# Shortening VectorE's path in a fused graph-convolution and mixture-of-experts kernel

### Which function is being tuned?

```python
def reference(x, src, dst, ...):                 # x 6250 x 256, 100000 edges sorted by dst
    # graph layer on the normalised rows
    h = _layernorm(x)
    summed = segment_sum(h[src], dst, 6250); deg = segment_sum(1, dst, 6250)
    out = concat([h, summed / max(deg, 1)]) @ weight          # 512 x 256
    x = x + out / norm(out) + bias
    # mixture of 8 experts, one per token, capacity 977
    h = _layernorm(x)
    probs = softmax(h @ gate_w + gate_b); idx = argmax(probs); prb = probs[idx]
    pos = running count of tokens with the same idx; kept = pos <= capacity
    y = (relu(h @ w1[idx] + b1[idx]) @ w2[idx] + b2[idx]) * prb * kept
    return x + nan_to_num(y)
```

### Which lines change?

Block numbers of the quads are packed, four to a 32-bit word, so that TensorE and VectorE load two words for a trip instead of eight values and unpack them by shifts and masks. The copies of gather indices and of the row to be sent go to ScalarE, as do the bias times the gate and the Newton step of the first norm. The routing takes 5 rounds instead of 9. In VectorE's trip `choose` and `finish_row` now stand in one interleaved chain with `new_row`, behind `select_quad(t, 3)`; TensorE's `down` waits for `count_read` where it waited for `row_ready`. ScalarE prepares a node block at the end of the trip before. TensorE's plan is not touched.

```diff
+        def take_blocks(eng, words, to):
+            for i, word in enumerate(words):
+                for h in range(4):
+                    eng.reg_alu(to[4 * i + h], word, (0, 6, 16, 22)[h], ALU.logical_shift_right)
+                    eng.reg_alu(to[4 * i + h], to[4 * i + h], 63, ALU.bitwise_and)
...
-                if j == 0:
-                    pool.wait_ge(idx_ready, t * QS + (k + 1))
+                if j == 0 and k % 2 == 0:
+                    pool.wait_ge(idx_ready, t * 2 + (k // 2 + 1))
...
+            def gather_rows(t, half):
+                act.activation(idx[:, half * 2 * TQ:(half + 1) * 2 * TQ].rearrange("p (q j) -> p q j", j=TQ),
+                               src_t[:, ds(t * QS + half * 2, 2), :], ACT.Copy).then_inc(idx_ready, 1)
...
+            def out_bias(c):
+                act.wait_ge(ys_in, 32 * c)
+                act.activation(b2_b[:, :], b2_b[:, :], ACT.Identity, scale=ys[:, C_GATE:C_GATE + 1]
+                               ).then_inc(bias_ready, 1)
...
             def exponent(t):
                 act.wait_ge(logit_ready, t + 1)
-                act.activation(g8[:, 1, :], g8[:, 0, :], ACT.Exp, bias=sm[:, 16:17],
-                               accum_out=sm[:, 17:18]).then_inc(exp_ready, 1)
+                act.activation(g8[:, 1, :], g8[:, 0, :], ACT.Exp, scale=-1.0, bias=sm[:, 16:17],
+                               accum_out=sm[:, 17:18])
+                if not isinstance(t, int):
+                    act.wait_ge(disp_out, 16 * t)
+                act.activation(sent[:, :], row[:, :], ACT.Copy).then_inc(exp_ready, 1)
...
             def row_norm(t):
                 act.wait_ge(z_ready, t + 1)
                 act.activation(hid_t[:, KD:2 * KD, :], ps_a[:, 0:KD, :], ACT.Square,
                                accum_out=sm[:, 0:1])
                 act.drain()
-                rsqrt_start(sm[:, 2:3], sm[:, 0:1], sm[:, 1:2]).then_inc(norm_ready, 1)
+                rsqrt_start(sm[:, 2:3], sm[:, 0:1], sm[:, 1:2])
+                act.drain()
+                act.activation(sm[:, 3:4], sm[:, 0:1], ACT.Identity, scale=sm[:, 2:3])
+                act.drain()
+                act.activation(sm[:, 4:5], sm[:, 3:4], ACT.Identity, scale=sm[:, 2:3])
+                act.drain()
+                act.activation(sm[:, 5:6], sm[:, 4:5], ACT.Identity, scale=-0.5, bias=half3[:, :])
+                act.drain()
+                act.activation(sm[:, 6:7], sm[:, 5:6], ACT.Identity, scale=sm[:, 2:3]).then_inc(norm_ready, 1)
...
+            def trip(t, chunk=True, next_known=None):
                 c = chunks(t)
-                act.load([blk], ntab[0:1, ds(t, 1)])
                 act.wait_ge(xl_ps, t + 1)
                 act.activation(cat_t[:, 0:KD, :], ps_a[:, 0:KD, :], ACT.Copy).then_inc(xlt_ready, 1)
-                prepare_node(t, act.snap(blk, min_val=0, max_val=NB - 2))
+                gather_rows(t, 1)
                 if chunk:
                     chunk_rows(c)
                     act.load(code, ctab[0:1, ds(t, 1), :])
...
                 if chunk:
                     act.wait_ge(xc_ps, c)
                     act.activation(xc_t, ps_t[:, 0:KD, :], ACT.Copy).then_inc(xct_ready, 1)
+                    out_bias(c)
                 exponent(t)
                 row_norm(t)
                 if chunk:
-                    hidden(c, e)
+                    hidden(c, 0)
+                act.wait_ge(count_ps, t + 1)
+                gather_rows(t + 1, 0)
+                if chunk:
+                    hidden(c, 1)
+                    relus(c, e)
                 next_row(t)
-
-            with act.Fori(0, C0) as t:
+                prepare_node(t + 1, next_known)
...
                 def load_quads():
 
-                    pe.load(next_regs, qtab[0:1, ds(t * QS + QS, QS), :])
+                    pe.load(words, qwords[0:1, ds((t + 1) * (QS // 2), QS // 2)])
 
                 def turn_quads():
-                    for now, then in zip(regs, next_regs):
-                        pe.reg_mov(now, then)
+                    take_blocks(pe, words, regs)
...
-                                pe.wait_ge(row_ready, t + 1)
+                                pe.wait_ge(count_read, t + 1)
...
-            def quad_rows(q, k):
-
-                dve.tensor_copy(idx[:, k * TQ:(k + 1) * TQ], src_t[:, ds(q, 1), :]).then_inc(idx_ready, 1)
...
-                    dve.tensor_tensor(seen[:, :], ps_b[:, D + EX:D + 2 * EX], seen[:, :], ALU.add)
+                    dve.tensor_tensor(seen[:, :], ps_b[:, D + EX:D + 2 * EX], seen[:, :], ALU.add
+                                      ).then_inc(count_read, 1)
 
                 def s2():
                     dve.tensor_reduce(sm[:, 22:23], g8[:, 6, :], AX, ALU.max)
+                    dve.wait_ge(exp_ready, t + 1)
+                    dve.reciprocal(sent[:, C_GATE:C_GATE + 1], sm[:, 17:18])
 
...
+            def new_row(t, known):
+
+                def s0():
+                    dve.wait_ge(norm_ready, t + 1)
+                    dve.wait_ge(exp_ready, t + 1)
+                    dve.wait_ge(x1_out, 16 * (t + 1))
+                    dve.scalar_tensor_tensor(out=row[:, 0:D], in0=ps_a[:, 0:KD, :].rearrange("p k d -> p (k d)"),
+                                             scalar=sm[:, 6:7], in1=xb[:, :],
+                                             op0=ALU.mult, op1=ALU.add).then_inc(xb_free, 1)
+                    dve.tensor_copy(row[:, C_NODE:C_NODE + 1], node_id[:, ds(known, 1)])
+
+                def s1():
+                    dve.tensor_tensor(row[:, 0:D], row[:, 0:D], gb_sb[:, :], ALU.add).then_inc(x1_ready, 1)
+
+                def s2():
+                    dve.bn_stats(bn[:, :], row[:, 0:D])
+
+                def s3():
+                    dve.bn_aggr(sm[:, 8:10], bn[:, :]).then_inc(var2_ready, 1)
+
+                def s4():
+                    dve.tensor_scalar(sm[:, 10:11], sm[:, 9:10], EPS, None, ALU.add)
+
+                return [s0, s1, s2, s3, s4]
...
             def normalise_row(t):
+                dve.drain()
...
-            def send_copy(t):
-
-                def copy():
-                    if not isinstance(t, int):
-                        dve.wait_ge(disp_out, 16 * t)
-                    dve.tensor_copy(sent[:, :], row[:, :])
-
-                return [nothing, copy]
-
             def route(t):
 
                 def s0():
                     dve.wait_ge(logit_ps, t + 1)
-                    dve.tensor_tensor(g8[:, 0, :], ps_b[:, D + 2 * EX:D + 3 * EX], gateb_sb[:, :], ALU.add)
+                    dve.scalar_tensor_tensor(out=g8[:, 0, :], in0=ps_b[:, D + 2 * EX:D + 3 * EX], scalar=-1.0,
+                                             in1=gateb_sb[:, :], op0=ALU.mult, op1=ALU.subtract)
 
                 def s1():
-                    dve.tensor_reduce(sm[:, 16:17], g8[:, 0, :], AX, ALU.max, negate=True).then_inc(logit_ready, 1)
+                    dve.tensor_reduce(sm[:, 16:17], g8[:, 0, :], AX, ALU.min).then_inc(logit_ready, 1)
 
                 def s2():
-                    dve.wait_ge(exp_ready, t + 1)
-                    dve.reciprocal(sm[:, 18:19], sm[:, 17:18])
+                    dve.scalar_tensor_tensor(out=g8[:, 3, :], in0=g8[:, 0, :], scalar=sm[:, 16:17],
+                                             in1=rev9[:, :], op0=ALU.is_equal, op1=ALU.mult)
 
                 def s3():
-                    dve.tensor_scalar(g8[:, 2, :], g8[:, 1, :], sm[:, 18:19], None, ALU.mult)
+                    dve.tensor_reduce(sm[:, 25:26], g8[:, 3, :], AX, ALU.max)
 
                 def s4():
-                    dve.tensor_reduce(sent[:, C_GATE:C_GATE + 1], g8[:, 2, :], AX, ALU.max)
-
-                def s5():
-                    dve.scalar_tensor_tensor(out=g8[:, 3, :], in0=g8[:, 2, :], scalar=sent[:, C_GATE:C_GATE + 1],
-                                             in1=rev9[:, :], op0=ALU.is_equal, op1=ALU.mult)
-
-                def s6():
-                    dve.tensor_reduce(sm[:, 25:26], g8[:, 3, :], AX, ALU.max)
-
-                def s7():
+                    dve.tensor_scalar(hot[:, :], rev9[:, :], sm[:, 25:26], valid[:, ds(t, 1)],
+                                      ALU.is_equal, ALU.mult).then_inc(hot_ready, 1)
                     dve.tensor_scalar(sm[:, 19:20], sm[:, 25:26], valid[:, ds(t, 1)], None, ALU.mult)
 
-                def s8():
-                    dve.tensor_scalar(hot[:, :], rev9[:, :], sm[:, 19:20], None, ALU.is_equal).then_inc(hot_ready, 1)
-
-                return [s0, s1, s2, s3, s4, s5, s6, s7, s8]
+                return [s0, s1, s2, s3, s4]
...
-                    dve.wait_ge(ys_in, 32 * c)
-                    dve.tensor_tensor(y[:, :], ps_b[:, 0:D], b2_b[:, :], ALU.add).then_inc(y_read, 1)
-
-                def s1():
-                    dve.tensor_scalar(y[:, :], y[:, :], ys[:, C_GATE:C_GATE + 1], None, ALU.mult)
-
+                    dve.wait_ge(bias_ready, c)
+                    dve.scalar_tensor_tensor(out=y[:, :], in0=ps_b[:, 0:D], scalar=ys[:, C_GATE:C_GATE + 1],
```

(154 more changed lines are left out.)

7 lines of the change are left out of this document (2 added, 5 removed).

### What did one profiled run look like?

The page is one execution under the profiler, slowest core; times in us unless marked ns, Lnnn a source line. Parts: engine busy times, 40 slices in busy tenths (PEclk is TensorE's granted clock), DMA queues, the critical chain, the costliest instruction groups (busy, mean ns, idle before and its releaser), DMA issues.

```text
span 1401.3 us, 29269 instructions
## 1 busy us (share of the span) xinstructions
PE 1123.6 (80%) x4989; PEld 822.9 (59%) x4990; DVE 868.7 (62%) x3856; ACT 464.6 (33%) x1360; POOL 910.9 (65%) x931
## 2 busy tenths in 40 slices
PE   1076666798989898888889898989888898987786
PEld 1054555566666666666666666666666666654454
DVE  8645454566666666666666666666666666765443
ACT  3511111233333333333333333333333333334333
POOL 3166666777777777777777777777777777741101
PEclk9989787899999999999999999999999999999999
DMA  7686877644443444444443434343434434421111
GB/s 246 202 268 200 234 227 204 182 117 130 120 132 116 136 119 133 116 128 119 117 123 110 123 111 122 109 128 110 118 113 117 120 109 121 113 80 43 46 39 35
DMA packets 113601, 183.38 MB, mean 131 GB/s; under 512 B 21419, under 2 KB 84448, under 8 KB 113584
## 3 DMA queue, kind: packets, MB, share of 16 engines
q0 software_dynamic: 43328, 109.52, 27.4%
q1 hardware_dynamic: 70256, 73.69, 17.6%
HBM read 155.29 MB, written 35.83 MB: 136 GB/s over the span
## 4 chain that ended last, share of the span: by engine, by line
DVE 28%; PE 27%; DVEq 22%; issue 17%; DMA 3%; ACT 2%; SPq 0%; ACTq 0%; POOLq 0%; POOL 0%
PE ps_q L726 13%; DVEq L1301 8%; PE ps_h L792 6%; DVE sel L1037 6%; PE ps_t L800 3%; PE ps_a L783 2%; DVEq L894 2%; DMA b_b<-in_L_ffn_b 2%; DVE acc L1046 2%; PE ps_b L811 2%; DVEq L1108 2%; DVEq L1037 1%; DVE row L1150 1%; DVEq L1064 1%; DMA out<-ys,node_i 1%
## 5 line engine op out<-in xcount | busy, mean ns | idle before, releaser
L461 POOL DMA_INDIRECT ring<-xn_d,idx x784 | 791.6, 1010 | 319.0 <-issue 159.3
L726 PE MATMUL ps_q<-ring,sel 128*128 128x257 f32 x1952 | 581.9, 405 | 155.5 <-DVE sel L1037 128.5
L726 PEld LDWEIGHTS ps_q<-ring,sel 128*128 128x128 f32 x1952 | 347.2, 195 | 295.2 <-issue 233.2
L1037 DVE SCALAR_TENSOR_TENSOR sel<-lane,block,dst_t 128x512 f32<-128x512 bf16 x245 | 184.3, 752 | 125.8 <-issue 77.4
L811 PE MATMUL ps_b<-w_sb,hid_t 128*128 x832 | 213.8, 385 | 16.2 <-ACT hid_t L626 16.2
L1046 DVE TENSOR_TENSOR acc<-acc,ps_q 128x257 f32 x245 | 103.4, 422 | 184.8 <-issue 161.6
L792 PE MATMUL ps_h<-w_sb,hid_t 128*128 x416 | 199.6, 607 | 6.2 <-ACT hid_t L594 6.2
L811 PEld LDWEIGHTS ps_b<-w_sb,hid_t 128*128 128x128 f32 x832 | 153.5, 190 | 49.0 <-issue 30.1
L621 ACT ACTIVATE hid<-ps_h 128x512 f32<-128x512 f32 x104 | 62.1, 597 | 190.3 <-PE ps_h L792 190.3
L626 ACT ACTIVATE hid_t<-ps_t,b_t 128x128 f32<-128x128 f32 x416 | 113.2, 383 | 31.7 <-PE ps_t L800 31.7
L783 PE MATMUL ps_a<-gw_sb,cat_t 128*128 128x256 f32 x416 | 116.8, 408 | 3.2 <-ACT cat_t L589 3.2
(11 more groups left out here) (194 smaller groups left out, 1224.3 us busy)
## 6 DMA issues: line engine op xcount, KB each, us to landing
w_sb<-in_L_ffn_w SPq DMA_DIRECT2D x32, 512.0 KB, 10.7
ring<-xn_d,idx POOLq DMA_INDIRECT x784, 2.9
disp_d<-hid SPq DMA_DIRECT2D x8, 1040.0 KB, 8.3
xs<-disp_d SPq DMA_DIRECT2D x53, 130.0 KB
ys<-disp_d SPq DMA_DIRECT2D x53, 130.0 KB
b_b<-in_L_ffn_b SPq DMA_DIRECT2D x53, 128.0 KB
xb<-in_x SPq DMA_DIRECT2D x51, 128.0 KB
out<-row SPq DMA_DIRECT2D x51, 128.0 KB
```

Of the source, the lines that this page charges most:

```text
L461: pool.indirect_dma_start(ring[:, (k % 2) * TQ + j, 0:D], None, xn_d[:, :], bass.IndirectOffsetOnAxis(ap=idx[:, k * TQ + j:k * TQ + j + 1] ...
L726: mm = pe.matmul(ps[:, 0:AW], sel[:, s, j, :], ring[:, (k % 2) * TQ + j, 0:AW], start=(j == 0), stop=(j == TQ - 1), skip_group_check=True)
L1037: dve.scalar_tensor_tensor(out=sel[:, s, :, :], in0=lane[:, :].rearrange("p (j m) -> p j m", j=1).to_broadcast((P, TQ, P)), scalar=block0[ ...
```

### What were the times without the change?

| | |
|---|---|
| time, median of 3 (lowest to highest) | 1399.7 us (1396.71 to 1404.33) |
| profiled execution | 1403.11 us, span 1401.3 us |
| PE (TensorE matmul) busy | 1123.6 us, 80% |
| POOL (GpSimd) busy | 910.9 us, 65% |
| DVE (VectorE) busy | 868.7 us, 62% |
| ACT (ScalarE) busy | 464.6 us, 33% |
| chain that ended last | DVE 28%, PE 27%, DVEq 22%, issue 17% |
| TensorE's granted clock, 400 to 1200 us | 1.00 of full speed |

### Did it help?

Slower: a run takes 11.4% more time than it did.

The changed kernel takes 1561.76 us (median of 8, 1558.75 to 1563.01) against 1400.45 us for the kernel before (8 runs, 1396.71 to 1405.73). The ratio is 1.114, 95% interval 1.1125 to 1.1164: slower by 161 us.

What follows compares the result with a forecast made beforehand. VectorE and TensorE were taken to bound a 24.04 us trip in turns; +4.9 + 0.3 - 1.31 - 0.3 = +3.6 us a trip, about +147 us over 41 trips on 1399.7, gave 1545 us, range 1480 to 1595 us.

Steps and rivals of the forecast that it cites:

- The wait at down: TensorE's down step, behind the third quad, waits for VectorE's late read of the counts: 4.9 us later a trip.
- TensorE's waits that go: In each trip TensorE's 1.31 us wait for a selection matrix goes, and 0.3 us of smaller gaps.
- small gaps: Smaller gaps in TensorE's trip, subtracted at 0.3 us a trip.
- Unpacking registers on TensorE's queue: Unpacking the packed block numbers on TensorE's queue may add 0.3 us a trip.
- The sum: Per trip +4.9 + 0.3 - 1.31 - 0.3 = +3.6 us, so 27.6 us; over 41 trips about +147 us.
- What bounds a trip: Main loop before the change: VectorE and TensorE bound a trip of 24.04 us in turns.
- Outside the main loop: First 8 trips hardly change; in trips without quads shorter chains gain a little, ScalarE's bias wait may cost as much.
- ScalarE's new wait for the bias: In front of the hidden layer's second half; may cost as much as shorter chains gain in trips without quads.
- The rival: VectorE reads counts before TensorE ends the third quad; 1.31 and about 0.3 us won per trip, near 1335 us; chance 0.06.

### Why was the prediction right, and which terms of it were off?

**Main cause.** The change moved VectorE's reading of the routing counts (with the rest of `finish_row`) into the chain behind the fourth quad's selection, while TensorE's down step, which overwrites the bank that holds the counts, kept its place right behind the third quad. In 36 of the 41 trips with a chunk TensorE therefore stands idle for 5.3 to 5.4 us until VectorE gets there (194.7 us in all), and its clock falls meanwhile. Moved alone into the old kernel, the late `finish_row` made it 1404 to 1621 us. In the changed kernel its price depends on where the choice of the next chunk stands, which the change had moved into the same chain: with the choice put back early, putting `finish_row` back too took the kernel from 1562 to 1439 us; with the choice left late, it took it only to 1528 us, since the long chain then held up TensorE's next wait, for the gating row (1.42 us). The choice put back alone won nothing (1562 us).

**The wait at down.** The prediction put down 4.9 us later. In the changed kernel it starts 826.42 - 821.09 = 5.33 us behind the end of the third quad, where it had been 0.22 us: 5.1 us later. From the end of one trip's third quad to the end of its fourth, on TensorE, it was 12.55 us in a kernel in which four added matmuls a trip, whose result nothing uses, kept the clock up in the wait, and 7.67 us in the kernel before: +4.88 us. This step was right in mechanism and size.

**TensorE's waits that go.** The prediction subtracted 1.31 us (the wait for a selection matrix, behind the register load that the change moves away) and 0.3 us of small gaps, and added 0.3 us for unpacking registers on TensorE's queue. In the kernel with added matmuls the other three quads were 0.38, 1.44 and 0.82 us shorter than before, 2.64 us together. The 1.31 us was right. The rest, small gaps and unpacking together, was put at 0 and came to -1.3 us.

**Unpacking registers on TensorE's queue.** In the changed kernel TensorE stands still before a visit, with nothing shown that it waits for, for at most 0.4 us at a time and 7.8 us within 800 us, or 0.3 us a trip. That fits the predicted 0.3 us, though no run separates the unpacking from the rest there. It is far too small for a kernel without the long wait: with the counts and the choice both put back early, TensorE stood still for 2.20 us at the block start shown (66.5 us in 30 such gaps within 800 us), and moving the unpacking ahead of its wait for the gating row took that kernel from 1439 to 1377 us.

**The clock.** The prediction had no term for it; this is the largest one missed. While TensorE waits, its granted clock falls from 1.00 to 0.50, and in the trip read it was still there 3 us after the matmuls had begun again, so that the down step took 2.07 us instead of 1.12 us. Filling the wait with matmuls that nothing uses kept the clock at 1.00 and made the kernel 64 us faster (1562 to 1498 us). In the steady trips that is 28.4 against 26.3 us, so about 2.2 us a trip.

**The sum.** Predicted: +3.6 us in each of 41 trips, +147 us, 1545 us. Measured, in steady trips: +4.88 for the wait, -2.64 for the gaps with the unpacking, +2.2 for the clock, so about +4.4 us (28.4 for 24.05). But only 36 of the 41 trips have the wait, and the mean of all 41 is 27.76 - 23.91 = +3.85 us, +158 us. That 1545 us came within 17 us of 1562 us is in part luck: a clock term left out, gaps undersized, and five trips without the wait cancelled in part.

**What bounds a trip.** The prediction had VectorE and TensorE bound the trips of the kernel before in turns, and left GpSimd out. Within 800 us of that kernel's steady trips GpSimd was busy for 610.2 us in 599 transfers; with 0.30 us before each that is 790 us, so its queue was almost full as well. In the changed kernel the wait hides this (515.8 us in 508 transfers, 668 of 800 us), so the forecast did not suffer by it.

**Outside the main loop.** The prediction had no change for the first 8 trips and a near balance for the end. It was -4.2 us and +7.4 us. That ScalarE's new wait for the bias costs the time at the end was not tested. The old kernel with the late `finish_row` alone has 156.5 us there, as the kernel before (157.0 us), and the changed kernel and its five variants, which keep the rest of the change, have 163 to 170 us, so it belongs to one of the other edits; which, stays open.

**The rival** was that VectorE, with less to do, would be ahead of TensorE and read the counts in time in every trip, near 1335 us. The prediction doubted it because the fourth quad crosses a block boundary, so that VectorE's first selection for it needs a buffer that the third quad's visit still reads. The trace bears this out both ways. In the trip read VectorE waited there 4.19 us for TensorE, so its saved work bought idle time on the wrong side of that point. In the five trips without a boundary in the fourth quad the rival's mechanism did occur: down started 0.22 us behind the third quad, and the clock stayed up (1.13 us for the down step). Even in every trip it would hardly have given 1335 us, which is 22.4 us a trip: in the fastest variant, at 1377 us, most steady trips took 23.1 us, with GpSimd busy throughout.

### What carries over to other kernels?

Shortening one engine's queue helps only if every result that another engine waits for comes no later than before; list, for each step that is moved back, who waits for it and where in that engine's fixed order the wait stands. A short read that frees a buffer belongs ahead of the long work, not in a chain with it, even if the chain has free slots. And price a new wait of TensorE at more than its length, since the work behind it may run at half clock (2.2 us more for 5.3 us of wait here); put register work where matmuls are queued ahead of it, not behind a wait. When one wait is removed, look for the next that stood behind it: here the late choice cost nothing before, and 90 us after. Last, count the transfers of an engine that no chain shows: GpSimd's queue was almost full, and limits what the other engines can win.

### What did the runs show of the hardware that was not expected?

- A wait of 5.3 us costs TensorE about 2.2 us more in slow matmuls behind it: four records of a down step took 2.07 us at a granted clock of 0.50, and 1.12 us at 1.00. Eight more matmul records a trip, 3.68 us of work without use, made the kernel 64 us faster.
- 16 register steps on TensorE's queue behind a semaphore wait can hold its next matmul by up to 2.2 us, and the profile shows that as idle time ended by "issue", not as busy time. Placed where matmuls are under way, the same steps left a smaller gap (0.54 us in the trip shown) and the kernel took 61 us less.
- GpSimd's 18 indirect transfers a trip, most about 0.95 us each with 0.30 us of issue, ran without a longer gap at 23.1 us a trip in the fastest variant. The kernel before, at 24.05 us in its steady trips, was already within 4% of that pace (some 38 us over the 41 trips), and its queue was as full. About 0.55 us of the difference in a trip is that its transfers were longer, 1.02 us on average for 0.99 us (18 a trip); some took 1.36 to 1.40 us, and why is not shown.
